# Feature attention: token-major queries, keys and feature arguments in fp32r, with folded weights

## The chip, the cores and the metric

The program runs on the 8 cores of one Trainium2 chip. Four cores share one row of the input, so every core does the attention of 1024 tokens; the rest of a die does the same at the same time. The time is that of the slowest core in device microseconds (us). A profile shows one execution on its slowest core: TensorE (PE; PEld for its weight loads), VectorE (DVE), ScalarE (ACT), GpSimd (POOL) and SyncE (SP), which issues the DMAs.

## The reference

Twelve residual blocks follow each other, each on a layer-normalised x of width 128. The eleventh is the one in question, a causal linear attention with 16 heads of width 64 and 64 random features per head:

```
q, k, v = heads(x @ wq.T), heads(x @ wk.T), heads(x @ wv.T)     # 16 heads x 64
phi(t)  = exp(t @ omega.T - 0.5 * sum(t * t)) / sqrt(64)        # per head and token
kv, ks  = cumsum(phi(k) v), cumsum(phi(k))                      # over the tokens
out     = (phi(q) kv) / (phi(q) ks + 1e-6)
x       = x + out @ wo.T + bo
```

## The kernel before

Each core walks through the stages one after another; a stage is a block with one program for each engine, and the next begins when all engines have left it. Ahead of a feature attention stand the norm (it also issues the stage's DMAs: those in `loads` are waited for before it ends, those in `ahead` land later and raise `late_in`) and a `split_stage`, which splits fp32 matrices into a high part in fp32r and a low part that is the rest. A product of split operands takes three fp32r matmuls (`split_product`, L1492: high x high, high x low, low x high) of up to 512 columns; a product in plain fp32 takes two passes for each 128 columns here (x16 in a row of the trace is eight such matmuls). `project_tokens` (L2305) makes 128 tokens x 1024 outputs of six fp32r matmuls.

`feature_attention` (L2751) has eight chunks of 128 tokens. In chunk n TensorE computes scores, adds what the state gives (`past`, L2937) and what the chunk itself gives (`intra`, L2914), makes the state's update (L2952), turns z (L324) and makes the output y (L2972). Between these it works ahead for chunk n+1: keys and queries feature-major in plain fp32 (L2856), values token-major (L1495 to L1497), and the arguments of the exponential: the split keys or queries times the split omega (L1495 to L1497), and their split squares times a matrix of -0.5 (L2867), ten matmuls for each. ScalarE's exponentials give phi_k and phi_q feature-major (L3103, L3109); the keys are turned back to token-major (L324) for the update. ScalarE and VectorE copy products out and make the high and low parts (L3077 to L3085, L2987 to L2993), GpSimd squares (L2844) and splits the next chunk's tokens (L2299 to L2302), VectorE masks the scores (L3010), adds to the state (L3043), makes z (L3049 to L3054) and adds y to x (L3063). The order on each engine is written out by hand in `chunk`, and counting semaphores join them. PSUM has eight banks in pairs: 0 and 1 for scores, update and arguments; 2 and 3 for keys, queries, values and y; 4 to 7 for the attention's output, then for turned keys and turned z.

## Time and profile before

| | |
|---|---|
| two runs | 1445.5 and 1557.07 us, median 1501.28 |
| profiled execution | 1446.49 us, span 1444.7 (cores 1432.1 to 1444.7) |
| busy, share of the span | PE 85%, PEld 67%, DVE 66%, ACT 49%, POOL 34% |
| mean granted TensorE clock | 0.900 on the slowest core, 0.900 to 0.910 on all |

The profiled execution is one on its own, and its time holds a little more than the span from the first to the last instruction. Shares of busy time are means over twelve stages with different limits. The feature attention with its split stage lies from 1172 to 1375 us.

### The profile page before, as it was taken

The numbers are of one execution on the slowest core, as the hardware profiler recorded it, in microseconds if no ns is written. First come the engines' busy times: TensorE is split into PE (matmuls) and PEld (weight loads), VectorE is DVE, ScalarE is ACT, GpSimd is POOL, SyncE is SP. The second block draws the span as 40 slices with busy tenths as digits, with TensorE's granted clock in tenths as the row PEclk, the third lists the DMA queues.
The fourth block names the chain that finished last, engine by engine and source line by source line (L and its number), as shares of the span: only waits on it lengthen the run. The fifth ranks groups of instructions, "written<-read, shape, count | busy, mean of one in ns | idle before, by whom it ended". The sixth has DMA issues, their size and how long they took to land. (4 is left out here: it accounts for less than half of the span.)

```text
span 1444.7 us, 20482 instructions; the slowest of 8 cores (1432.1 to 1444.7 us)
## 1 busy us (share of the span) xinstructions
PE 1224.3 (85%) x7165; PEld 973.4 (67%) x7165; DVE 959.4 (66%) x1846; ACT 710.3 (49%) x1364; POOL 487.4 (34%) x443
## 2 busy tenths in 40 slices
PE   5887899969997999797399999689677959999966
PEld 2553688737875888575277777567455648899865
DVE  2453788776657788678454555569797855666578
ACT  3204566568756665564332322365456743434254
POOL 0111254111203443255343433137558532212153
PEclk9677999978998999799599999699699979999968
DMA  1102510020005300230200000230303010000030
GB/s 45 40 0 62 190 57 1 1 86 1 1 3 179 114 1 1 88 118 7 91 2 1 1 1 1 70 114 24 119 0 118 1 66 1 1 2 2 1 119 4
DMA packets 35334, 62.54 MB, mean 43 GB/s; under 512 B 7160, under 2 KB 17400, under 8 KB 34976
## 3 DMA queue, kind: packets, MB, share of 16 engines
q1 hardware_dynamic: 35232, 61.24, 13.2%
q8 instruction: 57, 0.93, 0.3%
q14 instruction: 45, 0.37, 0.1%
HBM read 60.93 MB, written 0.29 MB: 42 GB/s over the span
## 5 line engine op out<-in xcount | busy, mean ns | idle before, releaser
L1495 PE MATMUL banks<-moe_a_xn_high,moe_a_w_up_high 128*128 128x512 f32 x256 | 105.5, 412 | 8.2 <-DVE moe_a_combT L577 4.4
L1496 PE MATMUL banks<-moe_a_xn_low,moe_a_w_up_high 128*128 128x512 f32 x256 | 104.0, 406 | 0.0
L1497 PE MATMUL banks<-moe_a_xn_high,moe_a_w_up_low 128*128 128x512 f32 x256 | 103.8, 405 | 0.0
L1110 ACT ACTIVATE moe_b_silu<-banks 128x512 f32<-128x512 f32 x96 | 57.5, 599 | 77.8 <-PE banks L1497 77.4
L1110 ACT ACTIVATE moe_a_silu<-banks 128x512 f32<-128x512 f32 x96 | 57.5, 599 | 77.7 <-PE banks L1497 77.2
L1130 DVE TENSOR_TENSOR moe_a_full<-moe_a_silu,banks 128x512 f32<-128x512 f32 x96 | 65.8, 685 | 39.7 <-ACT moe_a_silu L1110 36.7
L1130 DVE TENSOR_TENSOR moe_b_full<-moe_b_silu,banks 128x512 f32<-128x512 f32 x96 | 65.8, 685 | 39.3 <-ACT moe_b_silu L1110 36.7
L1495 PE MATMUL banks<-moe_a_hidden_high,moe_a_w_down_high 128*128 128x512 f32 x160 | 69.0, 431 | 24.9 <-DVE moe_a_hidden_low L839 17.0
L1134 DVE TENSOR_TENSOR moe_b_hidden_low<-moe_b_full,moe_b_hidden_high 128x512 fp32r<-128x512 f32 x96 | 87.0, 906 | 1.3 <-ACT moe_b_hidden_high L1117 1.3
L1134 DVE TENSOR_TENSOR moe_a_hidden_low<-moe_a_full,moe_a_hidden_high 128x512 fp32r<-128x512 f32 x96 | 86.9, 905 | 1.3 <-ACT moe_a_hidden_high L1117 1.3
L1495 PE MATMUL banks<-moe_b_xn_high,moe_b_w_up_high 128*128 128x512 f32 x192 | 77.8, 405 | 7.2 <-DVE moe_b_combT L577 4.4
L1496 PE MATMUL banks<-moe_b_xn_low,moe_b_w_up_high 128*128 128x512 f32 x192 | 77.1, 402 | 0.0
L1497 PE MATMUL banks<-moe_b_xn_high,moe_b_w_up_low 128*128 128x512 f32 x192 | 77.1, 402 | 0.0
L324 PE MATMUL banks<-ident,norm_xn 128*128 128x128 f32 x96 | 30.5, 435 | 49.1 <-ACT norm_xn L228 37.5
L839 DVE TENSOR_TENSOR moe_a_hidden_low<-moe_a_full,moe_a_hidden_high 128x512 fp32r<-128x512 f32 x48 | 56.4, 1196 | 17.3 <-ACT moe_a_hidden_high L788 17.0
L249 POOL TENSOR_SCALAR norm_xn<-x_residual,norm_rstd,norm_shift 128x128 f32<-128x128 f32 x40 | 17.9, 447 | 143.2 <-DVE norm_shift L196 143.2
L2052 DVE CUSTOM_DVE_ANT_0 window_chunks_biased<-banks,window_slope 128x256 f32<-128x256 f32 (+1 forms) x128 | 44.5, 404 | 30.7 <-PE banks L1985 30.0
L1495 PEld LDWEIGHTS banks<-moe_a_xn_high,moe_a_w_up_high 128*128 128x128 f32 x256 | 50.6, 198 | 20.5 <-POOL moe_a_w_up_low L1191 5.0
L1496 PE MATMUL banks<-moe_a_hidden_low,moe_a_w_down_high 128*128 128x512 f32 x160 | 64.1, 401 | 0.0
L1497 PE MATMUL banks<-moe_a_hidden_high,moe_a_w_down_low 128*128 128x512 f32 x160 | 64.1, 400 | 0.0
L2106 ACT ACTIVATE window_chunks_expd<-window_chunks_biased,window_chunks_low 128x256 f32<-128x256 f32 (+1 forms) x128 | 61.8, 485 | 0.7 <-DVE window_chunks_low L2052 0.5
L1495 PEld LDWEIGHTS banks<-moe_a_hidden_high,moe_a_w_down_high 128*128 128x128 f32 x160 | 31.0, 194 | 45.7 <-DVE moe_a_hidden_low L839 22.2
(521 smaller groups left out, 3554.7 us busy)
## 6 DMA issues: line engine op xcount, KB each, us to landing
moe_a_weight<-weights_by_expert SPq DMA_DIRECT2D x24, 512.0 KB, 10.6
moe_b_weight<-weights_by_expert SPq DMA_DIRECT2D x16, 512.0 KB, 8.9
moe_a_raw_up<-in_moe_up SPq DMA_DIRECT2D x2, 1024.0 KB, 10.4
moe_a_raw_down<-in_moe_down SPq DMA_DIRECT2D x2, 1024.0 KB, 13.1
window_slope<-in_win_slope SPq DMA_DIRECT2D x1, 2048.0 KB, 8.2
moe_b_raw_up<-in_moe_up SPq DMA_DIRECT2D x2, 1024.0 KB, 10.3
moe_b_raw_down<-in_moe_down SPq DMA_DIRECT2D x2, 1024.0 KB, 12.4
moe_a_raw_up<-in_moe_up SPq DMA_DIRECT2D x3, 512.0 KB, 6.3
```

The source lines that it names most:

```text
L249: pool.tensor_scalar(xn[:, t, :], x[:, t, :], rstd[:, t:t + 1], shift[:, t:t + 1], ALU.mult, ALU.add).then_inc(odd_ready, 1)
L324: return pe.transpose(out, in_, chip.ident[0:in_.shape[0], 0:in_.shape[0]])
L839: dve.tensor_tensor(low, full[:, c % 2, :], high.bitcast(F32), ALU.subtract).then_inc(hidden_done, 1)
L1110: act.activation(silu[:, k % 2, :], up_slot(k, 0), ACT.Silu).then_inc(silu_done, 1)
L1130: dve.tensor_tensor(full[:, k % 2, :], silu[:, k % 2, :], up_slot(k, 1), ALU.mult).then_inc(full_done, 1)
L1134: dve.tensor_tensor(hidden[1][:, k % HB, :], full[:, k % 2, :], hidden[0][:, k % HB, :].bitcast(F32), ALU.subtract).then_inc(low_done, 1)
L1495: pe.matmul(out, w_high, x_high, start=first, stop=False)
L1496: pe.matmul(out, w_high, x_low, start=False, stop=False)
L1497: return pe.matmul(out, w_low, x_high, start=False, stop=last)
L2052: last = dve.tensor_tensor_reduce(biased[r % 2][:, h, blocks, :].rearrange("p a j -> p (a j)"), scores_of(first)[:, h], slope[:, r, h, blo ...
L2106: act.activation(expd[r % 2][:, h, blocks_of(first), :], biased[r % 2][:, h, blocks_of(first), :], ACT.Exp, bias=low[:, r % 2, h:h + 1], s ...
```

## The change

The split stage gives way to a `fold_stage`. It multiplies omega into the weights of queries and keys once, on TensorE (16 matmuls in fp32), so that the arguments are a projection of x too, and splits five matrices of 128 x 1024: wq, wk, wv and the two folded ones. Two more matrices are loaded for it, wq and wk turned.

In a chunk, queries, keys, both arguments and values are token-major products of x with split weights. ScalarE squares queries and keys out of PSUM, VectorE sums the squares by head, halves the sums and subtracts them from the arguments; ScalarE's exponential works in place in SBUF. Both features are then turned by TensorE, and ScalarE copies them out of PSUM. The last products of queries and keys serve for the norms alone. GpSimd keeps the split of the tokens and the bias. The order on TensorE is: past, scores, next queries, scores, intra, next query arguments, update, intra, next keys and values, turned z, next key arguments, turned queries, output, turned keys. The loads that all engines wait for at the start are three instead of five; the fold waits for its own.

```diff
+def fold_stage(chip, omega, turned, folded, raw, raw_in, split):
+    with Stage(chip, "fold") as st:
+        product_done, high_done = st.sem("product_done"), st.sem("high_done")
+        block = st.block()
+        psum = chip.psum
+        def product(j):
+            return psum[:, 2 * j:2 * j + 2, :].rearrange("p a f -> p (a f)")
+        @block.tensor
+        def _(pe):
+            for j in range(2):
+                for m in range(BLOCKS):
+                    mm = pe.matmul(product(j)[:, m * P:(m + 1) * P], turned[j][:, m, :], omega[:, :], start=True, stop=True)
+                mm.then_inc(product_done, 1)
+        @block.scalar
+        def _(act):
+            for j in range(2):
+                act.wait_ge(raw_in[j], 16)
+                act.copy(split[j][0][:, :], raw[j][:, :]).then_inc(high_done, 1)
+                act.wait_ge(product_done, j + 1)
+                act.copy(folded[j][0][:, :], product(j)).then_inc(high_done, 1)
+            act.wait_ge(raw_in[2], 16)
+            act.copy(split[2][0][:, :], raw[2][:, :]).then_inc(high_done, 1)
+        @block.vector
+        def _(dve):
+            for j in range(2):
+                dve.wait_ge(high_done, 2 * j + 1)
+                dve.tensor_tensor(split[j][1][:, :], raw[j][:, :], split[j][0][:, :].bitcast(F32), ALU.subtract)
+                dve.wait_ge(high_done, 2 * j + 2)
+                dve.tensor_tensor(folded[j][1][:, :], product(j), folded[j][0][:, :].bitcast(F32), ALU.subtract)
+            dve.wait_ge(high_done, 5)
+            dve.tensor_tensor(split[2][1][:, :], raw[2][:, :], split[2][0][:, :].bitcast(F32), ALU.subtract)
...
+        raw_in = [st.sem(f"{n}_in") for n in ("wq", "wk", "wv")]
+        late = [(buf[:, :], chip.dram["fea_" + n], arrived) for n, buf, arrived in zip(("wq", "wk", "wv"), raw, raw_in)]
+        late += [(allowed[:, :], chip.dram["allowed"], late_in), (wo[:, :, :], chip.dram["fea_wo"], late_in),
+                 (bo[:, :], chip.dram["fea_bo"], late_in)]
+        norm([(omega[:, :], chip.dram["fea_omega"])] + [(buf[:, :, :], chip.dram[f"fea_{n}_turned"]) for n, buf in
+                                                        zip(("wq", "wk"), turned)], late)
+        fold_stage(chip, omega, turned, folded, raw, raw_in, split)
...
-        arg_ps = two(0)
-        k_ps, q_ps, v_ps, y_ps = two(2), two(2), two(2), psum[:, 3, 0:P]
+        k_ps, k_arg_ps, k_turned_ps = two(0), two(0), two(0)
+        q_ps, q_arg_ps, v_ps, y_ps = two(2), two(2), two(2), psum[:, 3, 0:P]
         out_ps = psum[:, 4:8, 0:R * (WIDE + 1)].rearrange("p a (s f) -> p a s f", f=WIDE + 1)
-        kt_ps, zT_ps = two(4), two(6)
+        q_turned_ps, zT_ps = two(4), two(6)
...
+            def queries(n, p):
+                pe.wait_ge(x_in, 3 * n + 6)
+                if n > 0:
+                    pe.wait_ge(y_read, n)
+                project_tokens(pe, q_ps, x_parts[p], split[0]).then_inc(q_done, 1)
+            def query_arguments(n, p):
+                pe.wait_ge(q_squared, n + 1)
+                project_tokens(pe, q_arg_ps, x_parts[p], folded[0]).then_inc(q_arg_done, 1)
+            def keys(n, p):
+                pe.wait_ge(state_done, n + 1)
+                project_tokens(pe, k_ps, x_parts[p], split[1]).then_inc(k_done, 1)
+            def key_arguments(n, p):
+                pe.wait_ge(k_squared, n + 1)
+                project_tokens(pe, k_arg_ps, x_parts[p], folded[1]).then_inc(k_arg_done, 1)
+            def values(n, p):
+                pe.wait_ge(q_arg_ready, n + 1)
+                project_tokens(pe, v_ps, x_parts[p], split[2]).then_inc(v_done, 1)
+            def turned_queries(n):
+                pe.wait_ge(q_tok_ready, n + 1)
+                pe.wait_ge(z_ready, n + 1)
                 for m in range(BLOCKS):
...
+                    mm = nc_t(pe, q_turned_ps[:, m * P:(m + 1) * P], q_tok[:, m * P:(m + 1) * P], chip)
+                mm.then_inc(q_turned, 1)
+            def turned_keys(n, p):
+                pe.wait_ge(k_tok_ready, n + 1)
                 for m in range(BLOCKS):
...
+                    mm = nc_t(pe, k_turned_ps[:, m * P:(m + 1) * P], k_tok[p][:, m * P:(m + 1) * P], chip)
+                mm.then_inc(k_turned, 1)
...
             def chunk(b, n, p, row_end, last):
-                pe.wait_ge(phi_q_ready, n + 2)
+                past(n)
+                pe.wait_ge(phi_k_ready, n + 1)
                 score_rounds(n, (0, 1))
-                pe.wait_ge(state_done, n + b + 2)
-                pe.wait_ge(kt_ready, n + 2)
-                pe.wait_ge(zT_ready, 2 * n + 2)
-                for m in range(BLOCKS):
-                    mm = pe.matmul(out_ps[:, m // 2, m % 2 * 2:m % 2 * 2 + 2, :], phi_q[:, m, :], state[:, m, :],
-                                   start=(m % 2 == 0), stop=False, skip_group_check=True)
-                mm.then_inc(past_done, 1)
                 if not last:
-                    pe.wait_ge(y_read, n + 1)
-                    keys(n + 1, 1 - p)
+                    pe.wait_ge(v_ready, n + 1)
+                    queries(n + 1, 1 - p)
                 pe.wait_ge(probs_done, n * R + 3)
                 score_rounds(n, (2, 3))
-                if not last:
-                    queries(n + 1, 1 - p)
+                pe.wait_ge(v_ready, n + 1)
                 intra(n, 0)
                 intra(n, 1)
+                if not last:
+                    query_arguments(n + 1, 1 - p)
...
-                    key_arguments(n + 1, b + 1)
+                    keys(n + 1, 1 - p)
                     values(n + 1, 1 - p)
                 pe.wait_ge(z_ready, n + 2)
                 for m in range(BLOCKS):
...
                     if m % PER_BANK == PER_BANK - 1:
                         mm.then_inc(z_turned, 1)
                 if not last:
-                    query_arguments(n + 1)
-                    turned_keys(n + 1)
-                    pe.wait_ge(v_ready, n + 3)
+                    key_arguments(n + 1, 1 - p)
+                    turned_queries(n + 1)
+                    pe.wait_ge(v_ready, n + 2)
                 for m in range(BLOCKS):
                     if m % PER_BANK == 0:
                         pe.wait_ge(zT_ready, 2 * n + 3 + m // PER_BANK)
                     mm = pe.matmul(y_ps, zT[:, m, :], wo[:, m, :], start=(m == 0), stop=(m == BLOCKS - 1))
                 mm.then_inc(y_done, 1)
+                if not last:
+                    turned_keys(n + 1, 1 - p)
...
+            def halved_norms(n, j, squared):
+                step = 4 * n + 2 * j
+                dve.wait_ge(squared, n + 1)
+                dve.tensor_reduce(norms[j][:, :], by_head(squares[j]), AX_X, ALU.add).then_inc(norm_steps, 1)
+                dve.wait_ge(norm_steps, step + 1)
+                dve.tensor_scalar(norms[j][:, :], norms[j][:, :], 0.5, None, ALU.mult).then_inc(norm_steps, 1)
+                dve.wait_ge(norm_steps, step + 2)
+            def arguments(n, j, out, product, done, ready):
+                dve.wait_ge(done, n + 1)
+                dve.tensor_tensor(by_head(out), product.rearrange("p (h e) -> p h e", e=WIDE), spread(norms[j]),
+                                  ALU.subtract).then_inc(ready, 1)
+            def query_side(n):
+                halved_norms(n, 0, q_squared)
+                if n > 0:
+                    dve.wait_ge(q_turned, n)
+                arguments(n, 0, q_tok, q_arg_ps, q_arg_done, q_arg_ready)
+            def key_side(n, p):
+                halved_norms(n, 1, k_squared)
+                arguments(n, 1, k_tok[p], k_arg_ps, k_arg_done, k_arg_ready)
...
+                for r in range(R):
+                    take_scores(n, r)
                 if not last:
-                    take_k(n + 1)
-                take_scores(n, 2)
-                take_scores(n, 3)
-                if not last:
-                    rest_of_k(n + 1)
+                    query_side(n + 1)
...
-                    rest_of_q(n + 1)
-                if not last:
-                    take_kt(n + 1)
+                    key_side(n + 1, 1 - p)
...
+            def square_q(n):
+                act.wait_ge(q_done, n + 1)
+                if n > 0:
+                    act.wait_ge(q_arg_ready, n)
+                act.activation(squares[0][:, :], q_ps, ACT.Square).then_inc(q_squared, 1)
+            def square_k(n):
+                act.wait_ge(k_done, n + 1)
+                if n > 0:
+                    act.wait_ge(k_arg_ready, n)
+                act.activation(squares[1][:, :], k_ps, ACT.Square).then_inc(k_squared, 1)
+            def exp_q(n):
+                act.wait_ge(q_arg_ready, n + 1)
+                act.activation(q_tok[:, :], q_tok[:, :], ACT.Exp).then_inc(q_tok_ready, 1)
+            def exp_k(n, p):
+                act.wait_ge(k_arg_ready, n + 1)
+                act.activation(k_tok[p][:, :], k_tok[p][:, :], ACT.Exp).then_inc(k_tok_ready, 1)
             def take_v(n):
...
+                act.wait_ge(v_done, n + 1)
                 act.wait_ge(out_done, n + 1)
                 act.wait_ge(update_done, n + 1)
                 act.copy(v_aug[:, :, 0:WIDE], v_ps.rearrange("p (h e) -> p h e", e=WIDE)).then_inc(v_ready, 1)
+            def take_phi_q(n):
+                act.wait_ge(q_turned, n + 1)
+                act.wait_ge(score_done, n * R + 1)
+                act.copy(flat(phi_q), q_turned_ps).then_inc(phi_q_ready, 1)
             def take_phi_k(n):
...
+                act.wait_ge(k_turned, n + 1)
+                act.copy(flat(phi_k), k_turned_ps).then_inc(phi_k_ready, 1)
...
+                    square_q(n + 1)
+                    exp_q(n + 1)
+                    square_k(n + 1)
                     take_v(n + 1)
                 act.wait_ge(y_done, n + 1)
                 for half in range(2):
...
                     act.copy(flat(zT)[:, half * GROUP:(half + 1) * GROUP], zT_ps[:, half * GROUP:(half + 1) * GROUP]).then_inc(zT_ready, 1)
                 if not last:
                     take_phi_q(n + 1)
+                    exp_k(n + 1, 1 - p)
+                    take_phi_k(n + 1)
```

## Rows read from the trace of the kernel before

**Rows 1.** Busy time of each engine in two stretches; the clock follows POOL.

```profile
1165.00:1180.00 15.00, 5.89 (x28) 4.27 (x27) 7.78 (x33) 5.91 (x15) 3.06 (x9) 0.63 0.46 159
1216.41:1238.97 22.56, 22.34 (x203) 20.43 (x202) 14.10 (x19) 9.15 (x11) 5.12 (x5) 1.00 0.01 1
```

**Rows 2.** TensorE in order of time, one chunk: start, duration, instructions (each group's first).

```profile
1219.83 1.03 PE L324 MATMUL banks<-ident,features_phi_k 128*128 128x128 f32 x8
...
1220.70 1.95 PE L2972 MATMUL banks<-features_wo,features_zT 128*128 128x128 f32 x16
...
1222.58 1.16 PE L2904 MATMUL banks<-features_phi_q,features_phi_k 64*128 64x128 f32 x16
...
1223.67 2.06 PE L2937 MATMUL banks<-features_state,features_phi_q 128*128 128x130 f32 x16
...
1225.57 1.95 PE L2856 MATMUL banks<-features_xc,features_wk 128*128 128x128 f32 x16
...
1227.44 1.16 PE L2904 MATMUL banks<-features_phi_q,features_phi_k 64*128 64x128 f32 x16
...
1228.83 2.05 PE L2856 MATMUL banks<-features_xc,features_wq 128*128 128x128 f32 x16 [0.23 <-DVE features_kT L2987]
...
1230.72 1.90 PE L2914 MATMUL banks<-features_v_aug,features_probs 128*128 128x65 f32 x16
...
1232.55 1.15 PE L2952 MATMUL banks<-features_v_aug,features_k_tok 128*64 128x65 f32 x32
...
1233.63 2.00 PE L2914 MATMUL banks<-features_v_aug,features_probs 128*128 128x65 f32 x16
...
1235.44 0.48 PE L1495 MATMUL banks<-features_k_high,features_omega_high 128*128 128x512 f32 x1
...
1237.84 0.39 PE L1495 MATMUL banks<-features_wv_high,features_xc_high 128*128 128x512 f32 x1
...
1239.20 1.03 PE L324 MATMUL banks<-ident,features_z 128*128 128x128 f32 x8
```

**Rows 3.** In order of time: the split, first projection, first and last scores.

```profile
1172.34 0.30 ACT L1483 CAST features_omega_high<-features_omega 128x128 fp32r<-128x128 f32 x1 [0.27 <-PEq L74]
...
1173.82 1.23 DVE L1489 TENSOR_TENSOR features_wv_low<-features_wv,features_wv_high 128x1024 fp32r<-128x1024 f32 x1 [0.66 <-ACT features_wv_high L1483]
...
1177.29 3.75 PE L2856 MATMUL banks<-features_xc,features_wk 128*128 128x128 f32 x16 [5.63 <-POOL features_xc_low L2302]
...
1199.72 1.16 PE L2904 MATMUL banks<-features_phi_q,features_phi_k 64*128 64x128 f32 x16
...
1357.98 1.16 PE L2904 MATMUL banks<-features_phi_q,features_phi_k 64*128 64x128 f32 x16
```

**Rows 4.** VectorE and ScalarE in order of time, the chunk of rows 2.

```profile
1223.77 1.29 DVE L3010 SCALAR_TENSOR_TENSOR features_probs<-banks,features_allowed 128x512 f32<-128x512 f32 x2 [0.18 <-PE banks L2904]
...
1233.75 1.40 DVE L3043 TENSOR_TENSOR features_state<-features_state,banks 64x520 f32<-64x520 f32 x2 [0.66 <-PE banks L2952]
...
1236.16 1.22 DVE L3054 TENSOR_TENSOR features_z<-banks,features_inverse 128x1024 f32<-128x1024 f32 x1
...
1239.40 1.02 ACT L3097 COPY features_v_aug<-banks 128x1024 f32<-128x1024 f32 x1 [0.33 <-PE banks L1497]
```

**Rows 5.** ScalarE by line, 716 to 900 (gated attention); the last, 1180 to 1375.

```profile
L2707 ACT ACTIVATE gla_chunks_decay<-gla_chunks_decay 128x1024 f32<-128x1024 f32 x15 | 15.9, 1061 | 28.0 <-DVE gla_chunks_decay L2604 28.0
...
L2737 ACT ACTIVATE gla_chunks_square<-banks 128x1024 f32<-128x1024 f32 x7 | 7.2, 1030 | 0.0
...
L3103 ACT ACT_TABLE_LOAD x1 | 1.3, 1283 | 0.0
```

**Rows 6.** VectorE by line and shape: a reduction of 64 columns to 8.

```profile
L512 DVE TENSOR_REDUCE moe_b_best<-moe_b_prob 128x8 f32<-128x64 f32 x3 | 0.7, 219 | 1.1 <-ACT moe_b_prob L455 1.1
```

**Rows 7.** SyncE's issue of the keys' weights, and that transfer's size and landing.

```profile
1165.91 0.43 SPq L148 DMA_DIRECT2D features_wk<-in_fea_wk  x1
...
features_wk<-in_fea_wk SPq DMA_DIRECT2D x1, 512.0 KB, 4.8
```

More of the change, by code:

```diff
@@ L2756, in count @@
             return st.sem(name, ahead=1)
-        wq, wk, wv = (st.sb(n, [P, HID]) for n in ("wq", "wk", "wv"))
+        raw = [st.sb(n, [P, HID]) for n in ("wq", "wk", "wv")]
+        turned = [st.sb(n, [P, BLOCKS, D]) for n in ("wq_turned", "wk_turned")]
+        omega = st.sb("omega", [P, P])
+        split = [[st.sb(f"{n}_{part}", [P, HID], F32R) for part in PARTS] for n in ("wq", "wk", "wv")]
+        folded = [[st.sb(f"{n}_{part}", [P, HID], F32R) for part in PARTS] for n in ("q_features", "k_features")]
         wo = st.sb("wo", [P, BLOCKS, D])
@@ L2768, in feature_attention @@
         x_parts = [[st.sb(f"xc{p}_{part}", [P, P], F32R) for part in PARTS] for p in range(2)]
-        wv_parts = [st.sb(f"wv_{part}", [P, HID], F32R) for part in PARTS]
-        omega_parts = [st.sb(f"omega_{part}", [P, P], F32R) for part in PARTS]
-        half_parts = [st.sb(f"half_norm_{part}", [P, P], F32R) for part in PARTS]
-        k_parts, q_parts, k2_parts, q2_parts = ([st.sb(f"{n}_{part}", [P, BLOCKS, P], F32R) for part in PARTS]
-                                                for n in ("k", "q", "k2", "q2"))
-        ones = st.sb("ones", [P, 1])
-        qT, kT, q2, k2, phi_q, phi_k = (st.sb(n, [P, BLOCKS, P]) for n in ("qT", "kT", "q2", "k2", "phi_q", "phi_k"))
+        ones = st.sb("ones", [P, 1])
+        squares = [st.sb(f"{n}_squares", [P, HID]) for n in ("q", "k")]
+        norms = [st.sb(f"{n}_norms", [P, H]) for n in ("q", "k")]
+        q_tok = st.sb("q_tok", [P, HID])
+        k_tok = [st.sb(f"k_tok{p}", [P, HID]) for p in range(2)]
+        phi_q, phi_k = (st.sb(n, [P, BLOCKS, P]) for n in ("phi_q", "phi_k"))
         z, zT = st.sb("z", [P, HID]), st.sb("zT", [P, BLOCKS, P])
-        k_tok = st.sb("k_tok", [P, HID])
         probs = st.sb("probs", [P, H, P])
@@ L2830, in _ @@
         def _(pool):
-            pool.wait_ge(late_in, 16 * len(late))
+            pool.wait_ge(late_in, 16 * 3)
             pool.memset(ones[:, :], 1.0).then_inc(ones_done, 1)
@@ L2850, in _ @@
         @block.tensor
         def _(pe):
-            pe.wait_ge(late_in, 16 * len(late))
-            def feature_major(out, weights, p):
-                for m in range(BLOCKS):
-                    cols = slice(m * P, (m + 1) * P)
-                    mm = pe.matmul(out[:, cols], weights[:, cols], xc[p][:, :], start=True, stop=True)
-                return mm
-            def arguments(raw_parts, square_parts):
-                for half in range(2):
-                    cols = slice(half * GROUP, (half + 1) * GROUP)
-                    split_product(pe, arg_ps[:, cols], [part[:, :] for part in omega_parts],
-                                  [flat(part)[:, cols] for part in raw_parts], last=False)
-                    for part, squares in enumerate(square_parts):
-                        mm = pe.matmul(arg_ps[:, cols], half_parts[0][:, :], flat(squares)[:, cols], start=False, stop=(part == 1))
-                return mm
@@ L2899, in score_rounds, with past @@
+            def past(n):
+                pe.wait_ge(phi_q_ready, n + 1)
+                pe.wait_ge(state_done, n + 1)
+                pe.wait_ge(zT_ready, 2 * n + 2)
+                for m in range(BLOCKS):
+                    mm = pe.matmul(out_ps[:, m // 2, m % 2 * 2:m % 2 * 2 + 2, :], phi_q[:, m, :], state[:, m, :],
+                                   start=(m % 2 == 0), stop=False, skip_group_check=True)
+                mm.then_inc(past_done, 1)
             def score_rounds(n, rounds):
@@ L3044, in chunk @@
                 add.then_inc(state_done, 1)
-                if row_end and not last:
-                    clear_state(n + b + 3)
                 dve.wait_ge(out_done, n + 2)
@@ L3209, in _arrays @@
     upto = (ahead >= 0).astype(f)
-    two = np.kron(np.eye(2, dtype=f), np.ones((WIDE, WIDE), f))
     omega = np.zeros((P, P), f)
```

169 lines of the change are left out of this document (41 added, 128 removed).

## The prediction

> **What bounds the kernel now.** The change touches one of twelve stages, so the first question is how much of the span that stage has and which engine sets its pace. In the table of engines by stretch, one chunk of the feature attention takes 22.56 us, and TensorE is busy for 22.34 of them at a granted clock of 1.00, VectorE for 14.10 and ScalarE for 9.15 [rows 1]. So here TensorE is the bound and an instruction taken from it is worth its full length, as long as no wait takes its place. The order in time, read next, gives each group's length as the distance to the next group's start, which is safer than its own duration, because matmuls overlap [rows 2]: turned keys 0.87, output 1.88, scores 1.09, past 1.90, keys 1.87, scores 1.39 with the short wait behind them (their length is 1.09, so some 0.3 is wait), queries 1.89, intra 1.83, update 1.08, intra 1.81, key arguments 2.40, values 1.36. With the query arguments, the same ten matmuls as the keys' (2.40), and the turned z, eight transposes like the turned keys' (0.8), that is the chunk's 22.56. The only wait of TensorE is that 0.3. The chunks' starts, from the first scores at 1199.72 to the last ones at 1357.98 [rows 3], give 158.26 for seven chunks, 22.61 each.
>
> **The steady chunk, TensorE's own time.** Gone are the feature-major keys and queries in fp32 (16 passes each, 1.87 and 1.89) and both ten-matmul argument groups (2.40 each): 8.56. New are four token-major products of six fp32r matmuls each. The values are such a product and take 1.36; a group that follows fp32 work starts some 0.08 slower (the arguments' ten come to 2.40 where ten of the values' pace are 2.27), so I take 1.44, four of them 5.76. Also new is a second turning, of the queries, 0.87 like the keys'. The balance is 5.76 + 0.87 - 8.56 = -1.93, and without the 0.3 wait TensorE's sum falls from 22.26 to 20.33.
>
> **The steady chunk, the waits.** I follow the new order from the end of the new keys, t = 0, with the latencies that the rows show: ScalarE starts 0.2 after a group's end (values to their copy), VectorE 0.12 (update to state), and an engine's release costs TensorE 0.05 [rows 2, 4].
> - Values end at 1.36, turned z at 2.15. z needs the inverse and its product, which end 1.94 after the last intra [rows 2, 4]; keys take 1.44 in between, so z is there at 0.5: no wait.
> - Key arguments: they wait for ScalarE's square of the keys, 0.2 to 1.23 (1.03 for such a pass [rows 5]); no wait, end 3.59. Turned queries end 4.46, output 6.33; the copy of v (to 2.6) and the two halves of zT (to 3.7, as long together as one more copy) are there before.
> - Turned keys now need the exponential, and that is the longest chain. VectorE reduces the squares, halves them (to about 2.7), and subtracts from the arguments between 3.7 and 4.95 (1.22 for a pass that reads PSUM, like z's [rows 4]). ScalarE's queue has the copy of phi_q ahead of it, from 4.66 to 5.68, then the exponential takes 1.06 [rows 5]: 6.75. TensorE is free at 6.33 and waits 0.45. Turned keys end at 7.67.
> - Past ends at 9.56 and hides the copy of phi_k (7.9 to 8.9). Scores to 10.66, queries to 12.10: they hide the first two rounds of probs on VectorE (1.29 [rows 4]). Scores to 13.2, intra to 15.03, query arguments to 16.47 (squares ready at 13.4), update to 17.55, intra to 19.36.
> - The keys wait for the state, and VectorE does the query side before it: the reduction may start at 14.6 after the probs, subtraction 16.6 to 17.83, state 1.40 [rows 4] to 19.23. That is 0.1 before TensorE is there. No wait, but no slack. Keys end at 20.80.
>
> So a chunk takes 20.8, of which 0.45 is a new wait: 7 x (22.61 - 20.80) = 12.7 us less.
>
> The reduction of 128x1024 to 16 isn't in the trace. A reduction of 64 columns to 8 takes 0.22 [rows 6]; z's pass over 1024 columns takes 1.00 more for 960 more, so by that slope the reduction is 1.22 too, which I take. The ends are 0.22 (that row, were length free) and 16 of them, 3.5. Up to 1.75 it is hidden (2.0 between probs and subtraction, less 0.2 for halving).
>
> GpSimd loses its squares, which cost this path nothing, and the removed casts, rests and copies of ScalarE and VectorE lie beside TensorE's work: nothing.
>
> **The last chunk.** There past now stands ahead of the scores, and no queries follow: TensorE waits through two rounds of probs, 1.29 + 0.15, which past covered before: +1.3.
>
> **The start.** The split of three matrices runs from 1172.34 to 1175.05 and the first projection starts at 1177.29 [rows 3]. The fold takes its place: 16 fp32 matmuls, and behind them five casts on ScalarE and five rests on VectorE. TensorE is mostly at the lower of its two levels here, 1.2 of 2.4 GHz (granted 0.63 from 1165 to 1180 [rows 1]): the first projection's eight matmuls take 3.75 where 1.87 is the later pace [rows 2, 3]. So the products are ready at 1176.1 and 1179.8; ScalarE then casts the second one and wv (1.03 each, like the square), VectorE ends with 1.23 [rows 3] at about 1183.5: 8.5 later than the split. At full clock ScalarE's five casts bound it, end 1179.8, 4.7 later. I take 8.5, as the row in this place is slow.
> The way from there to the first past is shorter. Token-major products at half clock take 2.7 each: queries from 1185.7 to 1188.4, keys 1191.1, query arguments 1193.8; their subtraction to 1195.1, the keys' reduction and subtraction to 1197.9, exponential 1199.0, copies of v 1200.1 and phi_q 1201.1. If the clock rises after the keys, the chain is some 1.2 shorter; I take the middle, 1200.5. Past then starts where the scores started at 1199.72: +0.8. At a full clock in the fold it is 3.8 earlier; if the passes of ScalarE and VectorE line up worse by one of each kind at both places, 2 x (1.03 + 1.22) or some 5 later.
> The loads: two matrices of 512 KB more. The preload that the norm waits for has three transfers, as before; the third is now the second large one. The second large transfer of before was issued at 1165.91 and landed 4.8 later [rows 7], 1170.7, ahead of 1172.34. The last ones land some 2.5 later than before, 1176, well inside the fold. Nothing; if the fold were free of its 8.5, the loads would cost about 1.
>
> **The sum** is 0.8 - 12.7 + 1.3 = -10.6. The profiled execution took 1446.49 with a span of 1444.7, so 1435.9: I say 1436. The two runs shown, 1445.5 and 1557.07, lie far apart, and their median 1501.28 is a mean of both; the forecast is for executions like the profiled one, which is like the lower run. About 2%, 29 us, is what a measurement of this kernel can tell from no change; all of it would be 4 us of each chunk, where TensorE's own balance is 1.93.
>
> **The rivals.**
> 1. The new waits vanish and the fold is fast: period 20.33, start 3.8 earlier: 0.8 - 3.8 - 16.0 + 1.3 = -17.7, 1429. Against it: turned keys wait behind two ScalarE passes in a fixed order. Chance 0.10.
> 2. Table loads. Square and Exp now take turns on ScalarE. In the gated attention, Square and Exp take turns too, and its ScalarE groups hold no table load from the first chunk to the last [rows 5]. If they did reload, each costs 1.28 [rows 5]; three of the four in a chunk fall into ScalarE's idle time, that of the keys' exponential is on the path: 7 x 1.28 = 9 us back, and another 1.3 at the start, 1446. Chance 0.06.
> [...]
> 3. The start costs more: TensorE stays at the lower level through the fold, the start and the first chunk, +5 and a few more for the chunk: 1443. For it: the 0.63 above. Against: the last part of the start's chain is ScalarE's and VectorE's, whatever the clock. Chance 0.12.
> 4. Slower: VectorE's query side is late for the state, and so for the keys. It decides when the reduction passes 1.75; each us more is one more per chunk, as it is under no other work. At about 3.0 the gain is gone. At the upper end, 3.5, the query side gives 1.75 and the key side, whose exponential then starts at 6.3, another 0.6: 7 x 2.35 = 16.5, and the keys' reduction at the start 2.2: -10.6 + 18.7 = +8.1, 1455. For it: such a reduction is not in the trace, and the state had 0.1 of slack. Against: 0.22 for 64 columns lies on the slope of other passes. Chance 0.08.
>
> **How the numbers follow.** The forecast has 0.64. The range 1427 to 1449 takes in rivals 1 to 3 and a reduction of up to about 3, and leaves rival 4's end out. Faster by over 2% would be below 1417: 0.02, since it is beyond rival 1. Slower by over 2% is above 1475: 0.02, beyond the upper end of rival 4, only with two rivals together. Within: 0.96.
>
> **What would show it.** In the chunk: a period of 20.8, TensorE idle 0.4 to 0.5 ahead of the turned keys with the exponential of k_tok as releaser, no idle time ahead of the new keys (rival 4: idle there, released by the state), a reduction of 1.2. No table load after the first exponential (rival 2). A fold of about 11 us with TensorE at the lower level, and past at about 1200 (rivals 1 and 3). I am wrong if a product of six matmuls takes clearly more than 1.4, or if the fold's end is later than 1185.

## The result and the profile after

The changed kernel takes 1436.21 us (median of 11 executions), the kernel before 1447.87 beside it (10 executions): ratio 0.992, 95% interval 0.9905 to 0.9934. So it is some 12 us faster, within what I had called no change, and the predicted 1436 holds. Two of the 11 and three of the 10 executions, in which a die or both ran at a lower clock and which these two medians hold, are left out of every ratio here and of the times further on. The profiled execution took 1435.55 us with a span of 1433.8, against 1446.49 and 1444.7.

That the sum came out so close is in part luck: two of its steps were off in opposite directions. From the start of the split or fold to the end of the last chunk, core 3 takes 190.57 us where it took 202.56: -11.99, where I had -10.6. (The stages ahead end 1.5 earlier in this execution and those behind take 2.6 more; the change touches neither, but for the loads that the norm ahead issues.)

| part | predicted | measured on core 3 |
|---|---|---|
| start, to the first past (before: scores) | +0.8 | 23.84 against 27.38: -3.5 |
| seven chunks | -12.7 | 148.99 against 158.26: -9.3 |
| last chunk | +1.3 | 17.74 against 16.92: +0.8 |

One chunk of the changed kernel, in the table of engines by stretch (the view of [rows 1]; the clock follows POOL).

```profile
1211.92:1232.96 21.04, 20.77 (x186) 18.21 (x184) 11.41 (x19) 8.08 (x10) 1.10 (x3) 1.00 0.01 2
```

A chunk is 21.04 long where it was 22.56, and TensorE is still busy for all but 0.27 of it; VectorE lost 2.7 of busy time, GpSimd 4.0. The same chunk in the order of TensorE, start and duration (the view of [rows 2]):

```profile
1211.92 0.48 PE L1495 MATMUL banks<-features_k_features_high,features_xc_high 128*128 128x512 f32 x1
...
1213.39 1.03 PE L324 MATMUL banks<-ident,features_q_tok 128*128 128x128 f32 x8
1214.27 1.95 PE L2999 MATMUL banks<-features_wo,features_zT 128*128 128x128 f32 x16
1216.49 1.09 PE L324 MATMUL banks<-ident,features_k_tok 128*128 128x128 f32 x8 [0.27 <-ACT features_k_tok L3107]
1217.42 1.96 PE L2928 MATMUL banks<-features_state,features_phi_q 128*128 128x130 f32 x16
1219.30 1.16 PE L2937 MATMUL banks<-features_phi_q,features_phi_k 64*128 64x128 f32 x16
1220.39 0.50 PE L1495 MATMUL banks<-features_wq_high,features_xc_high 128*128 128x512 f32 x1
...
1221.99 1.16 PE L2937 MATMUL banks<-features_phi_q,features_phi_k 64*128 64x128 f32 x16
1223.08 2.00 PE L2947 MATMUL banks<-features_v_aug,features_probs 128*128 128x65 f32 x16
1224.89 0.48 PE L1495 MATMUL banks<-features_q_features_high,features_xc_high 128*128 128x512 f32 x1
...
1226.44 1.15 PE L2979 MATMUL banks<-features_v_aug,features_k_tok 128*64 128x65 f32 x32
...
1229.33 0.48 PE L1495 MATMUL banks<-features_wk_high,features_xc_high 128*128 128x512 f32 x1
...
1230.80 0.39 PE L1495 MATMUL banks<-features_wv_high,features_xc_high 128*128 128x512 f32 x1
...
1232.17 1.03 PE L324 MATMUL banks<-ident,features_z 128*128 128x128 f32 x8
```

From start to start: key arguments 1.47, turned queries 0.88, output with the wait behind it 2.22, turned keys 0.93, past 1.88, scores 1.09, queries 1.60, scores 1.09, intra 1.81, query arguments 1.55, update 1.08, intra 1.81, keys 1.47, values 1.37, turned z 0.79. The four new products take 6.09 where I had 5.76. The period, taken from the second to the last past, is 21.04 on each of the eight cores.

The start in order of time, TensorE, ScalarE and VectorE (the view of [rows 3]):

```profile
1170.85 3.75 PE L2765 MATMUL banks<-features_omega,features_wq_turned 128*128 128x128 f32 x16 [0.70 <-PEq L74]
...
1174.40 2.12 PE L2765 MATMUL banks<-features_omega,features_wk_turned 128*128 128x128 f32 x16
1174.64 1.01 ACT L2774 CAST features_q_features_high<-banks 128x1024 fp32r<-128x1024 f32 x1 [2.77 <-PE banks L2765]
...
1179.10 1.21 DVE L2786 TENSOR_TENSOR features_wv_low<-features_wv,features_wv_high 128x1024 fp32r<-128x1024 f32 x1
...
1182.63 0.63 PE L1496 MATMUL banks<-features_wq_low,features_xc_high 128*128 128x512 f32 x1
...
1183.06 0.63 PE L1497 MATMUL banks<-features_wq_high,features_xc_low 128*128 128x512 f32 x1
...
1185.10 0.39 PE L1496 MATMUL banks<-features_wk_low,features_xc_high 128*128 128x512 f32 x1
...
1185.33 0.39 PE L1497 MATMUL banks<-features_wk_high,features_xc_low 128*128 128x512 f32 x1
...
1194.67 3.35 PE L2928 MATMUL banks<-features_state,features_phi_q 128*128 128x130 f32 x16 [0.72 <-ACT features_phi_q L3118]
```

The fold is 9.48 long (1170.83 to 1180.31), and ScalarE stands idle for 2.77 us in it, for the first product. That one takes 3.75, the second 2.12: TensorE went from the lower level (1.2 GHz) to the higher one (2.4) within the fold (mean granted clock 0.50 from 1171.00 to 1174.40, 0.97 from there to 1180.00). The queries begin at the lower level again, 0.43 from matmul to matmul (granted 0.50 from 1182 to 1185), and the keys are back at 0.23.

VectorE and ScalarE in one chunk (the view of [rows 4]), and ScalarE by line over the stage (that of [rows 5]):

```profile
1214.47 1.01 ACT L3118 COPY features_phi_q<-banks 128x1024 f32<-128x1024 f32 x1 [1.15 <-PE banks L324]
1215.37 1.06 ACT L3107 ACTIVATE features_k_tok<-features_k_tok 128x1024 f32<-128x1024 f32 x1
...
1224.39 1.21 DVE L3017 TENSOR_REDUCE features_q_norms<-features_q_squares 128x16 f32<-128x1024 f32 x1
...
1226.64 1.22 DVE L3025 TENSOR_TENSOR features_q_tok<-banks,features_q_norms 128x1024 f32<-128x1024 f32 x1 [0.84 <-PE banks L1497]
...
1227.78 1.39 DVE L3063 TENSOR_TENSOR features_state<-features_state,banks 64x520 f32<-64x520 f32 x2
```

```profile
L3103 ACT ACTIVATE features_q_tok<-features_q_tok 128x1024 f32<-128x1024 f32 x8 | 8.5, 1058 | 33.8 <-DVE features_q_tok L3025 33.8
...
L3093 ACT ACTIVATE features_q_squares<-banks 128x1024 f32<-128x1024 f32 x8 | 8.2, 1025 | 32.8 <-PE banks L1497 32.8
...
L3103 ACT ACT_TABLE_LOAD x1 | 1.3, 1283 | 0.0
```

The reduction takes 1.21, as z's pass does (1.22), and the only table load is the one ahead of the first exponential.

### The profile page after: what moved, and what is told of

Same layout as the page of the kernel before. It is cut to its first block and busy times, and to the rows that moved or that the text cites. A ratio compares the mean times of both kernels' runs of the same rounds, so it can differ in the third digit from the quotient of the medians.

```text
span 1433.8 us, 20157 instructions; the slowest of 8 cores (1421.4 to 1433.8 us)
## 1 busy us (share of the span) xinstructions
PE 1210.2 (84%) x7037; PEld 953.9 (67%) x7037; DVE 943.8 (66%) x1848; ACT 704.4 (49%) x1358; POOL 454.2 (32%) x427
## 5 line engine op out<-in xcount | busy, mean ns | idle before, releaser
L1117 ACT CAST moe_b_hidden_high<-moe_b_full 128x512 fp32r<-128x512 f32 x96 | 59.0, 614 | 5.3 <-DVE moe_b_full L1130 5.3
## 6 DMA issues: line engine op xcount, KB each, us to landing
moe_a_weight<-weights_by_expert SPq DMA_DIRECT2D x24, 512.0 KB, 10.2
moe_b_raw_down<-in_moe_down SPq DMA_DIRECT2D x2, 1024.0 KB, 12.7
```

The source lines that it names most:

```text
L1117: act.copy(hidden[0][:, (k - 1) % HB, :], full[:, (k - 1) % 2, :]).then_inc(high_done, 1)
```

## The experiments

Theory A: a chunk's time is TensorE's own sum and two short waits, that of the turned keys for the exponential of k_tok (0.36: output 2.22 where I took 1.86 as its length) and that of the second scores for probs, which I read as 0.33 to 0.37 from the idle time ahead of their weight load. Rivals: B, VectorE's reduction sets the pace; C, the gain is the relief of GpSimd and VectorE; D, for the start: the fold lies on the path with its whole length. The chunk's period in the trace is the sharp measure; the times agree with it within their intervals.

**TensorE's time put back.** `values_twice`:

```diff
+                project_tokens(pe, v_ps, x_parts[p], split[2])
                 project_tokens(pe, v_ps, x_parts[p], split[2]).then_inc(v_done, 1)
```

> The six matmuls of the values are issued twice in every chunk (same result). Theory A: a chunk's time is TensorE's own sum plus two short waits (turned keys for the exponential of k_tok, second scores for probs). The values take 1.36 us in the trace of the changed kernel and stand between keys and turned z, where no engine's wait can hide them: 8 x 1.36 = +10.9 us, from about 1436 to 1447, so the whole gain goes. Theory C: the gain came from what GpSimd and VectorE no longer do (squares, casts, rests), not from TensorE's sum: under 3 us.

Ratio to the kernel before 0.9978 (0.9963 to 0.9993). The period is 22.40 to 22.43 on the four cores whose granted clock is 1.00 in the chunks (the other four, at 0.81, have 25.76): 1.36 more. Every us of TensorE is worth a us per chunk, and 1.36 more takes back most of the gain. C falls.

**VectorE's reductions.** `reduce_twice_q` and `reduce_twice_k`, the extra line with j == 0 and j == 1:

```diff
+                if j == 0 and n > 0:
+                    dve.tensor_reduce(spare[:, :], by_head(squares[j]), AX_X, ALU.add)
                 dve.tensor_reduce(norms[j][:, :], by_head(squares[j]), AX_X, ALU.add).then_inc(norm_steps, 1)
```

> VectorE sums the squares of the queries twice from the second chunk on (the other result is not used). Theory A: the query side has 0.84 us of idle time ahead of its subtraction, so of 1.22 us more, 0.4 remains; the state has another 0.1 before the new keys: +0.3 a chunk, 7 x 0.3 = +2 us. Theory B: VectorE's query side already sets the state's and so the keys' time: 7 x 1.22 = +8.5 us.

> VectorE sums the squares of the keys twice from the second chunk on (the other result is not used). Theory A: on the key side VectorE idles 1.23 us ahead of its subtraction, since it waits for TensorE's key arguments, and 1.22 us more just fits: 0 to +0.5 us. Theory B (VectorE's busy time as a whole is the bound): +8.5 us.

Queries: ratio 0.9919 (0.9889 to 0.9949), period 21.28 to 21.30 (+0.26 at the most). Keys: 0.9894 (0.9865 to 0.9923), period 21.05 to 21.06. In the trace of the first, VectorE's second reduction ends so late that the state is the keys' releaser, 0.16 ahead of their weight load (the matmuls move with it: intra, ahead of the keys, is 2.02 long where it was 1.81):

```profile
1223.26 1.21 DVE L3019 TENSOR_REDUCE features_spare_norms<-features_q_squares 128x16 f32<-128x1024 f32 x1
1224.38 1.21 DVE L3020 TENSOR_REDUCE features_q_norms<-features_q_squares 128x16 f32<-128x1024 f32 x1
...
1228.42 0.19 PEld L1495 LDWEIGHTS banks<-features_wk_high,features_xc_high 128*128 128x128 f32 x1 [0.16 <-DVE features_state L3066]
```

So B is not the bound, nor is the half of C that speaks of VectorE (1.2 us more of its work cost 0.26 and 0.01), but rival 4 of the prediction names a real limit: two reductions, 2.33 in all, cost 0.26, so the point from which it decides is at about 2.07 of reduction (I had 1.75), and 1.21 stays below it.

**GpSimd's squares put back.** `squares_on_gpsimd`:

```diff
+                for p, ready in enumerate((q_squared, q_arg_ready)):
+                    if n > 1:
+                        pool.wait_ge(ready, n)
...
+                        pool.tensor_tensor(spare[p][:, :, :], wo[:, :, :], wo[:, :, :], ALU.mult).then_inc(spare_done, 1)
```

> GpSimd again makes two products of 128x1024 in every chunk, of a matrix that is there anyway and into buffers that nothing reads; one starts when the squares of the queries are ready, the other when their arguments are. Theory A: GpSimd is on no path; what remains is that VectorE passes beside such a product are slower (1.88 instead of 1.22 us in the trace of before). The reduction has 0.84 us of cover, the state's addition 0.1: 0 to +4 us. Theory C: the relief of GpSimd and VectorE was the gain: +9 us or more.

Ratio 0.99 (0.9868 to 0.9931), median 1435.03, period 21.04 on five cores and 21.07 on three: nothing, or 0.03. C falls here too, as far as GpSimd goes. The products lie beside VectorE's reduction and its addition to the state, and neither is slower for it:

```profile
1244.26 1.89 POOL L2886 TENSOR_TENSOR features_spare_squares<-features_wo 128x1024 f32<-128x1024 f32 x1 [8.39 <-ACT features_q_squares L3101]
1245.45 1.21 DVE L3025 TENSOR_REDUCE features_q_norms<-features_q_squares 128x16 f32<-128x1024 f32 x1
...
1248.87 1.39 DVE L3071 TENSOR_TENSOR features_state<-features_state,banks 64x520 f32<-64x520 f32 x2
```

The slow pass that the expectation speaks of is another one. In the kernel before, VectorE's rest of the keys takes 1.88 in each of seven chunks, and in the chunk of the row below GpSimd's square, 1.89 long, starts 1.10 ahead of it; the next rest, with no square beside it, takes 1.22. The slow one reads two operands from SBUF, the reduction one, and the addition to the state one from SBUF and one from PSUM. Whether that is the difference was not tried.

```profile
1229.95 1.88 DVE L2993 TENSOR_TENSOR features_k_low<-features_kT,features_k_high 128x1024 fp32r<-128x1024 f32 x1
```

**The kernel before with less of TensorE.** `before_high_squares`:

```diff
-                    for part, squares in enumerate(square_parts):
-                        mm = pe.matmul(arg_ps[:, cols], half_parts[0][:, :], flat(squares)[:, cols], start=False, stop=(part == 1))
+                    mm = pe.matmul(arg_ps[:, cols], half_parts[0][:, :], flat(square_parts[0])[:, cols], start=False, stop=True)
```

> The kernel before, without the matmul of the low part of the squares in its argument groups (so the norms are less exact): four matmuls of 0.23 us fewer in each chunk, nothing else. Theory A: before the change the chunk was TensorE's sum too, so each removed matmul counts in full: chunk 22.61 -> 21.70, 8 x 0.91 = -7.3 us, ratio 0.995. Rival: VectorE's and ScalarE's casts and rests set the arguments' time and would come late: 0 to -3 us.

Ratio 0.9951 (0.9935 to 0.9967), median 1441.10 of four, period 21.83 on all cores, 0.73 less. The four matmuls are worth 0.91, and 0.17 of it comes back as a wait that was not there before, of the query arguments for VectorE's rest of q (turned z, ahead of them, is 0.96 long where it was 0.79):

```profile
1233.41 0.19 PEld L1495 LDWEIGHTS banks<-features_q_high,features_omega_high 128*128 128x128 f32 x1 [0.17 <-DVE features_q_low L2992]
```

So TensorE was the bound before as well, with the next engine close behind.

**The wait of the turned keys.** `exp_first`:

```diff
-                    take_phi_q(n + 1)
                     exp_k(n + 1, 1 - p)
+                    take_phi_q(n + 1)
```

> ScalarE's order in a chunk: the exponential of k_tok goes ahead of the copy of phi_q. Theory A: the wait ahead of the turned keys (0.33 us) is ScalarE's order alone. The subtraction ends at 1214.88, the exponential would end 1.1 later, at 1215.98, and the output matmuls end at 1216.2; phi_q is then copied under the turned keys. Chunk 21.04 -> 20.71, 7 x 0.33 = -2.3 us. Rival: past, right behind the turned keys, waits for phi_q instead (0.3 or more): 0.

The period is 20.66 to 20.68 on all cores, 0.36 to 0.38 less: most of the wait was ScalarE's order. The output is 1.78 long now, so my 1.86 was too much and the wait larger than 0.36. A little of the rival is left: past starts 0.07 behind the end of phi_q's copy, and it is 1.96 to the scores where it was 1.88. TensorE and ScalarE there:

```profile
1227.69 1.95 PE L2999 MATMUL banks<-features_wo,features_zT 128*128 128x128 f32 x16
...
1228.34 1.06 ACT L3107 ACTIVATE features_k_tok<-features_k_tok 128x1024 f32<-128x1024 f32 x1 [1.60 <-DVE features_k_tok L3025]
1229.31 1.00 ACT L3118 COPY features_phi_q<-banks 128x1024 f32<-128x1024 f32 x1
...
1229.47 1.07 PE L324 MATMUL banks<-ident,features_k_tok 128*128 128x128 f32 x8
...
1230.38 2.03 PE L2928 MATMUL banks<-features_state,features_phi_q 128*128 128x130 f32 x16
...
1232.34 1.16 PE L2937 MATMUL banks<-features_phi_q,features_phi_k 64*128 64x128 f32 x16
```

The time is not told apart from the changed kernel's: ratio 0.9908 (0.9883 to 0.9933).

**The wait of the second scores.** `past_split`:

```diff
-                past(n)
+                past(n, range(0, 6))
...
                     queries(n + 1, 1 - p)
+                past(n, range(6, BLOCKS))
                 pe.wait_ge(probs_done, n * R + 3)
```

> Past's first six of eight blocks stay ahead of the first scores, the last two (0.47 us) go behind the next queries. Theory A: the second scores wait 0.33 to 0.37 us in each chunk because VectorE's two rounds of probs are longer than the queries; with the scores 0.47 earlier that wait goes: chunk 21.04 -> 20.69, 7 x 0.35 = -2.4, and the last chunk's 1.37 falls by 0.47: -2.9 us in all. Rival: the gap is TensorE's own cost of a change of operand type behind fp32r work and stays: 0 in the chunk, -0.5 in all.

The rival holds: the period is 21.06 on seven cores and 21.07 on one, and only the last chunk is shorter (from past to output 13.28 on five cores, where the changed kernel has 13.72 at the least). Ratio 0.9918 (0.99 to 0.9935).

```profile
1235.28 0.50 PE L1495 MATMUL banks<-features_wq_high,features_xc_high 128*128 128x512 f32 x1
...
1235.38 1.29 DVE L3045 SCALAR_TENSOR_TENSOR features_probs<-banks,features_allowed 128x512 f32<-128x512 f32 x2 [2.89 <-PE banks L2939]
...
1236.78 0.61 PE L2929 MATMUL banks<-features_state,features_phi_q 128*128 128x130 f32 x4
...
1237.32 1.16 PE L2939 MATMUL banks<-features_phi_q,features_phi_k 64*128 64x128 f32 x16
...
1238.41 2.00 PE L2949 MATMUL banks<-features_v_aug,features_probs 128*128 128x65 f32 x16
```

VectorE ends the second round of probs at 1236.67, and the scores start at 1237.32: here they wait for nothing, and past, scores, queries and scores take 5.66 together, to the hundredth what they take in the changed kernel (1217.42 to 1223.08). The 0.37 that the trace puts ahead of the scores' weight load was no wait of that length, since the last matmul of the queries ran meanwhile. So there is one wait and not two, and TensorE's own sum is more than the 20.33 that I had (20.55, by `best` below).

**The fold.** `weights_first` takes wq, wk, wv ahead of the two products on ScalarE and VectorE (ScalarE's part is shown; VectorE follows the same order). `no_product` leaves the 16 matmuls out and casts the plain matrices twice, so its arguments are not those of the reference:

```diff
-            for j in range(2):
+            for j in range(3):
                 act.wait_ge(raw_in[j], 16)
                 act.copy(split[j][0][:, :], raw[j][:, :]).then_inc(high_done, 1)
+            for j in range(2):
                 act.wait_ge(product_done, j + 1)
                 act.copy(folded[j][0][:, :], product(j)).then_inc(high_done, 1)
```

> In the fold, ScalarE and VectorE take the three plain matrices first and the two products behind them. Theory D: the fold lies on the path and ends with ScalarE's and VectorE's queue, since ScalarE idles 2.77 us for the first product. With the new order the second product (ready at 1176.5) is the last: cast 1.0 and rest 1.2 end at 1178.8 instead of 1180.31: -1.5 us, the fold 8.0 instead of 9.5. Rival: the fold is covered by GpSimd's or a DMA's work behind it: 0.

> The folding itself is left out: the fold stage casts and splits five matrices, but two of them are the plain ones again in place of the products with omega (so the arguments are wrong). Theory D: TensorE's 16 fp32 matmuls, half of them at the lower clock, delay ScalarE's queue by 2.77 us of idle time and the last cast by a little more: the fold takes 6.3 instead of 9.5 us, and the time is 3.2 less. Rival: TensorE has then done nothing ahead of the stage's first projections and stays at the lower level longer, which gives 1 to 3 of the 3.2 back in the start and the first chunk.

With the new order the fold takes 7.9 to 8.7 us on seven cores (9.3 to 10.2 in the two profiles of the changed kernel). At like lengths of the second product that is 1.1 to 1.6 less, and the first past comes 0.6 to 2.8 sooner after the fold's start. On the eighth core the plain matrices land late, the casts wait for them, and the fold takes 10.6: the new order leans on the loads. Core 5, the last rest, which now ends the fold:

```profile
1169.96 1.23 DVE L2784 TENSOR_TENSOR features_k_features_low<-banks,features_k_features_high 128x1024 fp32r<-128x1024 f32 x1 [0.60 <-ACT features_k_features_high L2775]
```

The times cannot tell so small a difference: ratio 0.9905 (0.9876 to 0.9934). Without the product the fold takes 6.84 on every core and the ratio is 0.9897 (0.988 to 0.9913), median 1433.24, against 1436.42 (0.9919) for the changed kernel on the same chip: 3.2 less, though the intervals overlap. The traces are clearer: from the fold's start to the first past it is 21.5 to 22.6 on the eight cores, in the two profiles of the changed kernel 23.9 to 25.4. So the fold is on the path (D). The lower level lasts into the keys there (core 3: 0.43 from matmul to matmul through queries and keys), but the way from the queries to past is 12.9 to 14.0, in the changed kernel 12.6 to 14.1: the rival's price doesn't show.

**Together.** `all_three` joins the three edits and copies v behind phi_q and phi_k at the start:

> The three edits together (exponential of k_tok first, past split six and two, plain matrices first in the fold), and at the stage's start ScalarE copies v behind phi_q and phi_k, where past waited 0.72 us for phi_q. Theory A: they add up, as they act at four places: -2.3 - 2.9 - 1.5 - 0.7 = -7.4 us against the changed kernel, chunk 20.36, about 1429, ratio to the kernel before 0.987. Rival: with one wait gone the next engine is late (VectorE's query side, which has 0.1 us of slack for the state): -4 us or less.

Ratio 0.99 (0.9867 to 0.9933), five of six executions between 1428.65 and 1432.40 and the sixth at 1445.45, period 20.68 to 20.69: the exponential's 0.36, and nothing from past. `best` then keeps past whole but in the last chunk, and moves the key arguments:

```diff
                     values(n + 1, 1 - p)
+                    key_arguments(n + 1, 1 - p)
                 pe.wait_ge(z_ready, n + 2)
...
-                    key_arguments(n + 1, 1 - p)
                     turned_queries(n + 1)
```

> All edits that paid or should: exponential of k_tok ahead of the copy of phi_q, plain matrices first in the fold, v copied last at the start, past split (five blocks and three) in the last chunk alone, and the key arguments directly behind the values, so that of two products that follow fp32 work (1.47 us) only one is left and the other takes the pace of the values (1.37). Theory A': after the exponential's wait is gone, a chunk is TensorE's sum, and 0.10 of it is the slower first matmul behind fp32 work: chunk 20.67 -> 20.57. Against the changed kernel: 7 x 0.47 = -3.3, last chunk -0.7, start -2.2: -6.2 us, about 1430. Rival: the slower first matmul belongs to each new weight matrix and not to the fp32 work ahead of it: chunk 20.67, or the copies of zT, now 1.37 later, are late for the output: 20.8 or more.

> The changed kernel itself on the same chip, as the measure for the run before this one: ratio to the kernel before 0.992 as in its own measurement, chunk 21.04.

Period 20.55 to 20.56; the two executions that the ratio rests on took 1428.13 and 1429.98, ratio 0.9868 (0.9842 to 0.9893). The changed kernel on the same chip: 1436.42 (five executions), ratio 0.9919 (0.9904 to 0.9935), period 21.04. The intervals don't meet: `best` beats both kernels, by some 7 and 19 us. TensorE, core 2:

```profile
1227.55 0.41 PE L1495 MATMUL banks<-features_k_features_high,features_xc_high 128*128 128x512 f32 x1
...
1228.95 1.03 PE L324 MATMUL banks<-ident,features_z 128*128 128x128 f32 x8
1229.82 1.04 PE L324 MATMUL banks<-ident,features_q_tok 128*128 128x128 f32 x8
1230.70 1.95 PE L3001 MATMUL banks<-features_wo,features_zT 128*128 128x128 f32 x16
1232.48 1.04 PE L324 MATMUL banks<-ident,features_k_tok 128*128 128x128 f32 x8
1233.36 1.96 PE L2927 MATMUL banks<-features_state,features_phi_q 128*128 128x130 f32 x16
1235.24 1.16 PE L2937 MATMUL banks<-features_phi_q,features_phi_k 64*128 64x128 f32 x16
```

The period is near the expected 20.57, but not for the expected reason, so that is luck. Behind the values the group of the key arguments takes 1.40 (1.47 behind turned z), as expected; but turned z, now ahead of the turned queries, takes 0.87 where it took 0.79, and that undoes it. What is gone is the rest of the wait: from the output to the scores it is 4.54, in `exp_first` 4.65 (1227.69 to 1232.34). With the key arguments earlier, the exponential of k_tok ends 0.8 ahead of the turned keys, and phi_q's copy 0.8 ahead of past. So the wait cost 0.49 in the changed kernel: output and turned keys take 2.22 and 0.93 there, 1.78 and 0.88 here.

## Why the prediction was right, and where not

- **What bounds the kernel.** Right: TensorE, before and after. Time added to it (`values_twice`) and taken from it (`before_high_squares`) counts in full until another engine is late.
- **The steady chunk, TensorE's own time.** This step failed in one term: 1.44 for a product of six matmuls, and clearly more than 1.4 was the prediction's own sign of being wrong. It measures 1.47 behind intra or turned z, 1.60 for the queries and 1.55 for the query arguments: 6.09 instead of 5.76. I had added 0.08 for a group that follows fp32 work. The rows show two pieces: the first matmul of such a group is followed after 0.31 to 0.34 instead of 0.23, and some 0.09 more lies behind the last one where scores or update follow, whose tiles have 64 rows or columns. The second piece I first took for a wait. `past_split` shows that it is none, and that it isn't the product's either: with the rest of past behind them the queries take 1.50, and the 0.09 stands between that rest and the scores (0.54 for four matmuls that are 0.11 apart). In the kernel before it stood ahead of the scores too, in the output's 1.88; ahead of the turned keys the output takes 1.78 to 1.79. So TensorE's own sum has 0.33 more for the products and 0.09 less for the output, 20.57 by this and 20.55 in `best`, where I had 20.33. What causes the two pieces was not tried.
- **The waits.** Right in kind and place: one new wait, of the turned keys, 0.49 instead of 0.45, and no wait of the new keys. `exp_first` shows its cause, ScalarE's order, for all but 0.11 of it, and `best` removes that rest. A period of 21.04 instead of 20.80 is 1.7 us over seven chunks; the other 1.7 of the missing 3.4 is core 3's first chunk, 22.75 long, in which past runs at the lower clock (3.35; granted 0.53 from 1195.00 to 1198.30). On six of the eight cores that chunk takes 21.1 to 21.2.
- **The reduction** is 1.21 to 1.22, as by the slope of other passes. The Trainium skill, page "VectorE: DVE Perf Modes", section "The perf-mode tier table (the rule you actually need)", has this operation at its lowest rate whatever the operands; the trace agrees: it takes as long as VectorE's fp32 passes over two tensors.
- **The start.** This step failed in size and sign, +0.8 against -3.5. I took both products of the fold at the lower clock; the second ran at the higher one for the most part (2.12 on core 3, 1.95 to 3.21 on all): the fold is 9.5, not 11.2. Behind it I had 17.0 to past, it is 14.36: on core 3 the keys and all later products run at 0.23 from matmul to matmul.
- **The last chunk.** Right in kind (TensorE waits for probs, 1.37), +0.8 instead of +1.3.
- **Rivals.** The first can't come: without the wait the chunk is 20.55, not 20.33. The second did not come: Square and Exp, 16 each, share one load of 1.28. By the rule of the Trainium skill, page "ScalarE: Activation LUTs", section "Table sets: the hidden batching unit", that tables are loaded by set and not by function, the single load means that these two lie in one set here. The third was wrong in sign, though past at the lower clock in the first chunk, which it names, came on two cores of this profile; the fourth has its place but not its size.

The wait of the last chunk on TensorE:

```profile
1348.08 1.16 PE L2937 MATMUL banks<-features_phi_q,features_phi_k 64*128 64x128 f32 x16 [1.37 <-DVE features_probs L3042]
```

## What to carry to other kernels

Where one engine's sum is the bound, price its groups by start-to-start distances in the same neighbourhood, and compare whole stretches: up to a tenth lies at a border between two kinds of work, it can show in either neighbour, and it moves with the order. Four products came to 0.33 a chunk more than I had priced them, 2.3 us over seven chunks, while a group that lost such a border gave 0.09 back, and a group that looked 0.07 shorter only left that time to the next one. Idle time ahead of a weight load is not idle time of the matmuls; before you mend a wait, look whether the matmul ahead was still running. Once TensorE is the bound, the cheapest gains are in the order that makes it wait: a copy ahead of an exponential cost 0.36 to 0.38 per chunk, and a product that came too late for both the last 0.11.

## What the runs showed of the hardware

- TensorE's clock rose within the fold's 16 matmuls on all cores, at different points (second product 1.95 to 3.21), and on core 3 it was at the lower level again when the queries began. In the two profiles of the changed kernel, four cores had the second product at 1.95, wholly at the higher level; there the way from the queries to past was 14.0. On the core with 3.21 it was 13.35, on one with 2.12 it was 12.6: an early rise was no gain.
- In this kernel 0.09 us lies at the border where fp32 matmuls with 64-row tiles (the scores) follow other work, be it fp32 (past: 0.54 for four matmuls 0.11 apart) or fp32r (queries: 1.60 ahead of the scores, 1.50 ahead of past).
- Two GpSimd products of 128x1024 (1.89 each) beside VectorE's reduction and its addition to the state cost those nothing: 1.21 and 1.39, as without them. A VectorE pass with both operands in SBUF took 1.88 instead of 1.22 beside such a product, in the kernel before.
